# The q-k products of three attention cores: two float32r parts in the 64-row halves of TensorE in place of three bf16 parts

**Profiler page.** How to read it: one execution, slowest core, us unless ns; L and a number is a source line. 1 busy time by engine, 2 the same in 40 slices (tenths; PEclk the granted TensorE clock), 3 DMA queues, 4 the chain that set the end, 5 groups by cost and what they waited for, 6 DMA issues and landing times.

```text
span 1082.3 us, 20154 instructions
## 1 busy us (share of the span) xinstructions
PE 937.4 (87%) x7261; PEld 524.3 (48%) x7261; DVE 687.1 (63%) x1269; ACT 524.2 (48%) x1017; POOL 98.9 (9%) x115
## 2 busy tenths in 40 slices
PE   1898999998458899999999899467899999999988
PEld 0486666665433344443444577343343444443467
DVE  7974644545876876667764346767776866667152
ACT  1431445454131466665666544132356666666752
POOL 9600000001430000000000000022000000000010
PEclk9867999999675999999999989686799999999999
DMA  5320422110041301110010000006221111110001
GB/s 166 108 59 1 123 60 76 44 46 2 0 132 34 101 24 45 45 45 22 22 45 2 1 1 1 1 9 158 64 60 31 33 29 45 44 44 1 2 1 39
DMA packets 49685, 47.80 MB, mean 44 GB/s; under 512 B 8744, under 2 KB 43216, under 8 KB 49488
## 3 DMA queue, kind: packets, MB, share of 16 engines
q1 hardware_dynamic: 47744, 46.30, 15.6%
q10 hardware_dynamic: 1872, 0.55, 0.3%
HBM read 32.80 MB, written 13.63 MB: 43 GB/s over the span
## 4 chain that ended last, share of the span: by engine, by line
PE 69%; DVE 20%; ACT 5%; issue 4%; DMA 1%; POOL 1%; SPq 0%; DVEq 0%; ACTq 0%
PE pv_bank L461 17%; PE score_bank L441 13%; PE max_bank L403 12%; DVE neg_max L1077 10%; PE score_bank L445 5%; PE max_bank L407 4%; PE max_bank L655 2%; ACT probs L785 2%; PE score_bank L663 2%; PE max_bank L511 2%; DVE normed L1020 1%; PE score_bank L519 1%; DVE stats L996 1%; PE max_bank L534 1%; DVE qk_rest L1042 1%
## 5 line engine op out<-in xcount | busy, mean ns | idle before, releaser
L785 ACT ACTIVATE probs<-score_bank 128x512 f32<-128x512 f32 (+2 forms) x784 | 393.8, 554 | 310.9 <-PE score_bank L445 218.0
L1077 DVE TENSOR_REDUCE neg_max<-max_bank 128x4 f32<-128x1024 f32 (+7 forms) x416 | 417.8, 1046 | 167.5 <-PE max_bank L407 166.9
L403 PE MATMUL max_bank<-k_rows,q_rows 96*128 96x256 bf16 (+3 forms) x1024 | 263.9, 327 | 38.8 <-DVE neg_max L1077 29.6
L441 PE MATMUL score_bank<-q_rows,k_rows 98*128 98x512 bf16 (+3 forms) x1056 | 281.2, 313 | 8.1 <-ACT probs L785 6.3
L461 PE MATMUL pv_bank<-probs,v_group 128*32 128x512 f32 (+3 forms) x2112 | 206.7, 463 | 0.3
L441 PEld LDWEIGHTS score_bank<-q_rows,k_rows 98*128 98x128 bf16 x1056 | 99.5, 99 | 171.9 <-ACT probs L785 85.7
L403 PEld LDWEIGHTS max_bank<-k_rows,q_rows 96*128 96x128 bf16 x1024 | 92.3, 101 | 129.5 <-DVE neg_max L1077 74.5
L407 PE MATMUL max_bank<-causal_n,ident_b 128*128 128x128 bf16 x512 | 109.7, 228 | 0.0
L445 PE MATMUL score_bank<-causal_t,ident_b 128*128 128x128 bf16 x512 | 101.2, 223 | 0.0
L1441 POOL COPY v_group<-v_all 128x288 f32 (+1 forms) x24 | 11.7, 494 | 635.3 <-PE pv_bank L461 623.8
L407 PEld LDWEIGHTS max_bank<-causal_n,ident_b 128*128 128x128 bf16 x512 | 52.0, 102 | 34.5 <-issue 6.8
(11 more groups left out here) (260 smaller groups left out, 893.2 us busy)
## 6 DMA issues: line engine op xcount, KB each, us to landing
q_rows<-qk_parts SPq DMA_DIRECT2D x144, 96.0 KB
k_rows<-qk_parts SPq DMA_DIRECT2D x144, 96.0 KB
qk_parts<-qk_split SPq DMA_DIRECT2D x48, 256.0 KB, 3.6
b_qkv_w<-L_attn_b_w_qkv SPq DMA_DIRECT2D x1, 1536.0 KB, 10.3
x<-L_attn_a_x SPq DMA_DIRECT2D x2, 512.0 KB, 5.6
out<-x SPq DMA_DIRECT2D x4, 256.0 KB, 2.3
q_rows<-neg_max_rows SPq DMA_DIRECT2D x48, 8.0 KB
b_out_w<-L_attn_b_w_out SPq DMA_DIRECT2D x1, 512.0 KB, 11.3
```

Source lines behind the costliest of these rows:

```text
L403: mm = nc.tensor.matmul(bank[:, at + k:at + k + w], QA[par][0:MROW, qb // HQ, j, qb % HQ * P:(qb % HQ + 1) * P], KA[par][0:MROW, j, k0 + k ...
L441: mm = nc.tensor.matmul(bank[:, at:at + nq], KA[par][:, j, kb * P:(kb + 1) * P], QA[par][:, c, j, q0 - c * CH:q0 - c * CH + nq], start=u = ...
L785: nc.scalar.activation(PR[:, half + heads[0]:half + heads[0] + nh, 0:nq], st[n % ST_RING][:, 0:nh * nq].rearrange("p (h q) -> p h q", h=nh ...
L1077: v.tensor_reduce(nmax[:, heads[0]:heads[0] + nh, qb], src[:, :, 0:nk], AX.X, ALU.max, negate=True).then_inc(s.mfree, 1)
```

**Old kernel.**

- median of 3 runs: 1082.94 us (1081.7 to 1085.72)
- span of the profiled execution: 1082.3 us
- TensorE busy: 937.4 us, 87%
- TensorE weight loads: 524.3 us, 48%
- VectorE busy: 687.1 us, 63%
- ScalarE busy: 524.2 us, 48%
- share of the chain that ended last: TensorE 69%, VectorE 20%, ScalarE 5%
- q-k products for the maxima (line 403): x1024, 263.9 us
- q-k products for the exponentials (line 441): x1056, 281.2 us
- masks (lines 407 and 445): x1568
- values product (line 461): x2112 records, 206.7 us
- row maxima on VectorE (line 1077): x416, 417.8 us
- exponentials on ScalarE (line 785): x784, 393.8 us

**Task.**

```python
# x is (2, 1024, 128); 16 heads of 8 in each of the three attention cores
x = x + attn_a(layernorm(x))   # local window of 128 keys, mixed with a small latent attention
x = x + ffn(layernorm(x))      # causal attention over 1024 keys, then an expert layer
x = x + attn_b(layernorm(x))   # attention between channels, no core of the kind changed here
x = x + ffn(layernorm(x))      # the second causal attention

# the part that is changed, local and causal alike:
scores = jnp.einsum('bhqd,bhkd->bhqk', q, k) / np.sqrt(8)
scores = jnp.where(allowed, scores, NEG)
out = jnp.einsum('bhqk,bhkd->bhqd', softmax(scores), v)
```

**Patch.** q and k are kept as two float32r parts. A head takes 32 rows (two parts of q by two parts of k, eight each) and sits in the lower or upper 64 rows of the array; heads 0 and 1 of a group lie in rows 0 to 63, heads 2 and 3 in rows 64 to 127. Matmuls of a pair, one of each half, are issued one behind the other and write different banks. A mask is now added by two matmuls of 64 rows for each head, one for each half of the identity. A tile for the maxima holds at most 512 keys of each head; the maxima of rows with more keys come in two pieces that are combined. The stationary tile of the values product has 12 columns, not 32. The row maxima are stored by four small transfers for each half of a group in place of one, and rows are loaded by eight transfers in place of six.

```diff
-VW = 32
-PARTS = 3
-TERMS = PARTS * PARTS * HD
-MROW = 96
+VW = 12
+HALF = 64
+DROW = 4 * HD
+MROW = DROW + 1
 ROWS = MROW + 2
-KBLK = 5
+BLKS = 3
...
-        per = 1 if nk > 512 else 2 if nk > 256 else 4
-        for j in range(0, G, per):
-            maxes.append((qb, tuple(range(j, j + per)), k0, nk))
-    tiles = [[(j,) if s[3] > 256 else (j, j + 1) for j in range(0, G, 1 if s[3] > 256 else 2)]
-             for s in steps]
+        lo = max(0, (qb - 1) * P) if local else 0
+        end = (qb + 1) * P
+        for piece, k0 in enumerate(range(lo, end, 512)):
+            nk = min(512, end - k0)
+            for pairs in (((0, 1),) if nk <= 256 else ((0,), (1,))):
+                maxes.append((qb, pairs, k0, nk, piece, k0 + nk == end))
+    tiles = [[(0,), (2,), (1,), (3,)] if s[3] > 256 else [(0, 1), (2, 3)] for s in steps]
...
-        QKP = sb("qk_split", [P, 2, PARTS, B * S], BF16)
-        rest = sb("qk_rest", [P, 2, CH])
-        QA = [sb(f"q_rows{i}", [ROWS, S // CH, G, CH], BF16) for i in range(2)]
-        KA = [sb(f"k_rows{i}", [ROWS, G, S], BF16) for i in range(2)]
+        QKP = sb("qk_split", [P, 2, 2, B * S], F32R)
+        QA = [sb(f"q_rows{i}", [P, S // CH, 2, CH], F32R) for i in range(2)]
+        KA = [sb(f"k_rows{i}", [P, 2, S], F32R) for i in range(2)]
         VALL = sb("v_all", [P, B * H, TPB, HD + 1])
         VST = [sb(f"v_group{i}", [P, G, TPB, VW]) for i in range(2)]
         PR = sb("probs", [P, 2 * G, CH])
         UT = sb("pv_t", [P, GROUPS * S])
-        nmax = sb("neg_max", [P, G, TPB])
         HQ = TPB // 2
-        nmax2 = sb("neg_max_parts", [P, 2, P // (G * HQ), G, HQ], BF16)
-        nrow = [sb(f"neg_max_rows{i}", [2 * G * HQ, P], BF16) for i in range(2)]
+        nmax = sb("neg_max", [P, 2, 2, G, HQ])
+        nboth = sb("neg_max_whole", [P, G, HQ])
+        nrow = [sb(f"neg_max_rows{i}", [G * HQ, 2, P], F32R) for i in range(2)]
...
+            def add_masks(outs, mask, at):
+
+                for half in range(2):
+                    for h2, out in outs:
+                        rows = slice(h2 * HALF, (h2 + 1) * HALF)
+                        mm = nc.tensor.matmul(out, ide[rows, half, :], mask[rows, half, at], start=False,
+                                              stop=half == 1, skip_group_check=True)
+                return mm
+
             def max_tile(par, n, base):
 
-                qb, heads, k0, nk = plan.maxes[n]
+                qb, pairs, k0, nk, _, diagonal = plan.maxes[n]
                 slot = plan.slot[n]
                 bank = mx[slot % MAX_RING]
                 pe.wait_ge(s.mfree, base + slot + 1)
-                stride = 1024 // len(heads)
-                for u, j in enumerate(heads):
-                    at = u * stride
-                    for k in range(0, nk, 512):
-                        w = min(512, nk - k)
-                        mm = nc.tensor.matmul(bank[:, at + k:at + k + w], QA[par][0:MROW, qb // HQ, j, qb % HQ * P:(qb % HQ + 1) * P],
-                                              KA[par][0:MROW, j, k0 + k:k0 + k + w], start=(at + k) % 512 == 0,
-                                              stop=False, skip_group_check=True)
+                for u, p in enumerate(pairs):
+                    for h2 in range(2):
+                        rows, at = slice(h2 * HALF, h2 * HALF + MROW), h2 * 512 + u * nk
+                        mm = nc.tensor.matmul(bank[:, at:at + nk],
+                                              QA[par][rows, qb // HQ, p, qb % HQ * P:(qb % HQ + 1) * P],
+                                              KA[par][rows, p, k0:k0 + nk], start=u == 0, stop=not diagonal,
+                                              skip_group_check=True)
+                if diagonal:
                     m = nk if plan.local else P
-                    mm = nc.tensor.matmul(bank[:, at + nk - m:at + nk], idb[:, :],
-                                          mask_n[:, mask_n.shape[1] - m:], start=False, stop=True,
-                                          skip_group_check=True)
+                    for u, p in enumerate(pairs):
+                        outs = [(h2, bank[:, h2 * 512 + (u + 1) * nk - m:h2 * 512 + (u + 1) * nk]) for h2 in range(2)]
+                        mm = add_masks(outs, mask_n, slice(mask_n.shape[2] - m, mask_n.shape[2]))
...
-            def score_tile(par, k, m, base, group):
+            def score_pair(par, k, m, base, group):
 
                 c, kb, q0, nq, _, _, mask = plan.steps[k]
                 n = sum(len(t) for t in plan.tiles[:k]) + m
                 if k in (0, plan.chunk) and m == 0:
-                    pe.wait_ge(s.rows[k > 0], (group + 1) * 16)
-                bank = st[n % ST_RING]
-                pe.wait_ge(s.exp, base + plan.before(n) + 1 + ST_RING)
-                for u, j in enumerate(plan.tiles[k][m]):
-                    at = u * nq
-                    mm = nc.tensor.matmul(bank[:, at:at + nq], KA[par][:, j, kb * P:(kb + 1) * P],
-                                          QA[par][:, c, j, q0 - c * CH:q0 - c * CH + nq], start=u == 0, stop=mask is None,
-                                          skip_group_check=True)
-                    if mask is not None:
-                        mm = nc.tensor.matmul(bank[:, at:at + mask[1]], idb[:, :],
-                                              mask_t[:, mask[0]:mask[0] + mask[1]], start=False, stop=True,
-                                              skip_group_check=True)
-                mm.then_inc(s.sfull, 1)
+                    pe.wait_ge(s.rows[k > 0], (group + 1) * ROWD * 16)
+                outs = []
+                for h2 in range(2):
+                    bank = st[(n + h2) % ST_RING]
+                    pe.wait_ge(s.exp, base + plan.before(n + h2) + 1 + ST_RING)
+                    rows = slice(h2 * HALF, h2 * HALF + ROWS)
+                    for u, j in enumerate(plan.tiles[k][m + h2]):
+                        mm = nc.tensor.matmul(bank[:, u * nq:(u + 1) * nq], KA[par][rows, j % 2, kb * P:(kb + 1) * P],
+                                              QA[par][rows, c, j % 2, q0 - c * CH:q0 - c * CH + nq], start=u == 0,
+                                              stop=mask is None, skip_group_check=True)
+                    if mask is None:
+                        mm.then_inc(s.sfull, 1)
+                    outs.append(bank)
+                if mask is not None:
+                    at, w = mask
+                    for half in range(2):
+                        for h2 in range(2):
+                            rows = slice(h2 * HALF, (h2 + 1) * HALF)
+                            for u in range(len(plan.tiles[k][m])):
+                                mm = nc.tensor.matmul(outs[h2][:, u * nq:u * nq + w], ide[rows, half, :],
+                                                      mask_t[rows, half, at:at + w], start=False, stop=half == 1,
+                                                      skip_group_check=True)
+                            if half == 1:
+                                mm.then_inc(s.sfull, 1)
...
-                    mm = nc.tensor.matmul(pv[j * VW:(j + 1) * VW, at:at + nq], VST[par][:, j, kb, :],
+                    mm = nc.tensor.matmul(pv[j * 32:j * 32 + VW, at:at + nq], VST[par][:, j, kb, :],
...
-                        for m in range(tiles):
-                            part = slice(len(events) * m // tiles, len(events) * (m + 1) // tiles)
+                        for m in range(0, tiles, 2):
+                            part = slice(len(events) * m // tiles, len(events) * (m + 2) // tiles)
                             ring_events(events[part], nxt, group + 1, (i + (1 + par)) * LOADS)
-                            if m == ST_RING:
+                            if m == 2:
                                 values(par, k, group * nt, group)
-                            score_tile(to[0], to[1], m, to[2], to[3])
-                        if tiles <= ST_RING:
+                            score_pair(to[0], to[1], m, to[2], to[3])
+                        if tiles <= 2:
...
-                            v.tensor_tensor(rest[:, w, :], bank, QKP[:, w, 0, at], ALU.subtract).then_inc(s_dempty, 1)
+                            v.tensor_tensor(QKP[:, w, 1, at], bank, QKF[:, w, 0, at], ALU.subtract).then_inc(s_dempty, 1)
                         else:
-                            v.scalar_tensor_tensor(out=rest[:, w, :], in0=bank, scalar=bias[:, w:w + 1],
-                                                   in1=QKP[:, w, 0, at], op0=ALU.add, op1=ALU.subtract).then_inc(s_dempty, 1)
-                        toD.settled(dve)
-                        link(v.tensor_copy(QKP[:, w, 1, at], rest[:, w, :]))
-                        v.tensor_tensor(QKP[:, w, 2, at], rest[:, w, :], QKP[:, w, 1, at], ALU.subtract).then_inc(s.parts, 1)
+                            v.scalar_tensor_tensor(out=QKP[:, w, 1, at], in0=bank, scalar=bias[:, w:w + 1],
```

(162 more changed lines are left out.)

1 line of the change is left out of this document (removed).

**Forecast.** The prediction took TensorE to bound the attention cores. From 1083 us it took off 149 for the q-k stream, added 71 for the masks and took off 5 for the split: 1000 us, range 925 to 1100.

**Outcome.** New time over old: 1.2388, so slower.

The changed kernel takes 1343.3 us (median of 4 runs, 1332.34 to 1349.85), the kernel before 1084.33 us beside it: a ratio of 1.2388, 95% interval [1.2327, 1.2449]. It is 259 us slower.

A forecast was written before the change was run, and what follows sets the result against it.

The forecast's parts named there:

- the first one: Attention cores: TensorE bounds the kernel, busy 95% at the full granted clock in both steady stretches; no size given.
- the sum of columns: Causal group's q-k products: 36,864 columns, 15.4 us at 2.4 GHz; local group's: 15,360, 6.4 us.
- Half the stream of the q-k products: Attention cores: two heads side by side save 7.7 us a causal, 3.2 a local group, 149 us in all.
- VectorE leaves room: Causal cores: VectorE needs 23.5 us a group of about 33 us, so it leaves room.
- Each mask as two half-height matmuls: Attention cores: 64 more weight loads a causal group, half exposed, lose 3.2 us a group; 71 us in all.
- The 2.5 us for a local group: Local core: loss per group from the added mask weight loads, about 2.5 us, part of the 71 us.
- Splitting q and k by one VectorE pass, not three: Split of q and k: one VectorE pass for three gives some 5 us.
- The small row stores: Stores of the row maxima: four small ones instead of one are hidden behind other tiles, no cost.
- The other side: q-k products: float32r takes two passes or loads run serially; 1150 us at worst, about 1110 partly hidden; slower 0.24.

**Why the prediction was wrong.**

The forecast was 1000 us, range 925 to 1100; the kernel takes 1343.3 us. The step that failed is the first one, that TensorE stays at its full granted clock. The forecast read 95% busy at 1.00 from the causal stretches before and carried the 1.00 over to the sum of columns without asking what held it there. The few rows of the q-k products took it away.

- **Main cause.** In the causal cores after the change the granted clock is 0.50 (1.2 GHz) while TensorE is busy 98% of the time, and a group of four heads takes 51 us instead of 33. When only the rows of the q-k products were raised, from 33 and 35 in each half to 62 and 64, with zeros in the added rows of q, the clock went to 1.00 and the kernel from 1343 to 1112.8 us: 230 of the 259 us lost. In the other direction, the kernel before with only its q-k products cut from 96 and 98 rows to 33 and 34 (which leaves out part of their sums), all in bf16 and unpaired, fell to 0.50 and took 1768.5 us. The Trainium skill, "TensorE: Matmul & The Clock Gate", What's actually happening, says that the clock is halved by default and that activity releases it, by how busy the engine has recently been. The trace agrees on the two levels. It doesn't agree that a busy engine is enough: TensorE was 98 and 100% busy at 0.50, and the measurement decides. Nor do few rows bring the clock down everywhere: the local core of the changed kernel kept 1.00 (180 to 240 us) with 33 and 35 rows in each half, while that of the cut bf16 kernel fell to 0.50. What tells these two apart, and how the chip counts activity, no run here shows.
- **The narrower values product** (12 weight columns a head instead of 32), which the forecast didn't look at, is a lesser part: with the 32 columns put back alone the changed kernel took 1255.9 and 1306.9 us in two runs, with a clock that swung between its levels, but the 12 columns made alone in the kernel before changed nothing (1082.2 us, ratio 0.9984), and on top of the raised rows the 32 columns gave nothing either (1120.5 us beside 1112.8).
- **Half the stream of the q-k products, 149 us saved, 7.7 us of a causal group.** The mechanism is right, the size is not, even where the clock stayed up. With the clock at 1.00 two matmuls of 512 columns took 0.32 us as a float32r pair and 0.24 us as a bf16 pair, against 0.43 us one after the other before. A float32r weight load takes 184 ns, a bf16 one 94, about the difference between the pairs. The kernel with the raised rows took 1112.8 us with float32r operands and 1068.6 us with bf16 ones, which drop the lower bits of q and k. So even at full clock the change with float32r is some 30 us slower than the kernel before (ratio 1.0307, [1.0199, 1.0414], two runs), while pairs in bf16 are 1.3% faster. And what the stream saved didn't all reach the time: by the sum a causal group goes from 33 us to 28.5, measured were 33.7 us with float32r and 31.3 with bf16. In 100 us of the bf16 kernel TensorE waited 9.2 us for VectorE's row maxima, 3.3 us before. The forecast had said that VectorE leaves room, from its busy time alone. The Trainium skill, "TensorE: Matmul & The Clock Gate", Weight-path perf modes — Fast Weight Load (FWL) and DoubleRow, says that the fast weight load is on for 128 weights and any type but FP32; the two loads, 184 and 94 ns, agree with it if float32r counts as FP32 there.
- **Each mask as two half-height matmuls, 71 us given back.** They didn't cost that in the causal cores: four half-height masks took 0.10 us together, two full ones before 0.12. Loads in the two halves overlap: four took 0.12 us together. (The 2.5 us for a local group had no working: half of 98 ns exposed for each new load, as taken for a causal group, gives 3.3 us for its 68.) The forecast feared the loads of the wrong matmuls: those of the masks, and not those of q and k.
- **Splitting q and k by one VectorE pass, not three, 5 us saved.** It doesn't show in the sum. With the raised rows 57.9 and 130.7 us passed from the last values product of one core to the first q-k product of the next, 60.5 and 132.8 before; but then the first values product came 24.9 us later, 23.2 and 22.3 before. At the start of each core 32 row loads issued 0.46 us apart (318.49 to 333.29 us) replace 24 at 0.42 us (315.27 to 325.43 us before), and TensorE now waits for transfers, which it hardly did before. The waits of the kernel with the raised rows (us in total, times, longest):

```profile
PE max_bank L413 <- DMA k_rows<-qk_parts: 22.0, 11, 3.4
...
PE score_bank L455 <- DMA q_rows<-neg_max_rows: 8.6, 4, 3.5
```

- **The small row stores, "hidden behind other tiles".** The second of these rows shows that they weren't always: 8.6 us in four waits, where TensorE's matmuls waited 1.2 us, once, before.
- **Where the 30 us are.** Nearly all in the causal cores: from the first q-k product to the last values product they took 306 and 303 us in the profiled execution with the raised rows and float32r, 289 and 288 before, and 285 and 281 with the raised rows and bf16. The bf16 kernel has the same transfers and waits longer for them (29.6 and 9.5 us where the two rows above have 22.0 and 8.6). So the type of the operands accounts for more than the 30 us. What the transfers cost alone no run shows.
- **The other side.** The forecast named 1150 us at the worst (its own 1083 + 71 is 1154), from a float32r that needs two passes or loads that run one after the other. Neither happened: a float32r pair of 512 columns took as little as 0.24 us, and two loads of a pair 0.19 us together. The slow case came by the clock, which was in no term of the sum and in no rival.

**What to carry to other kernels.**

Before you cut the rows (or columns) of TensorE's matmuls, put a term for the clock in the sum: read the granted clock of the stretch, and price the whole stretch at 1.2 GHz as a rival. Everything on TensorE pays it, also the matmuls that weren't touched. If the clock falls, rows of zeros up to the array's half can bring it back; here they cost no time (a late local group, at full clock either way, took 20.8 us with and without them). And price a packed pair by its stream plus the weight loads of its type: a pair of float32r mostly won a quarter here, one of bf16 nearly half. Then ask what TensorE will wait for once it is faster: of a causal group's 33 us the bf16 pairs saved only 1.7.

**What was not expected of the hardware.**

- TensorE at 1.2 GHz almost without pause: busy 494 of 495 us (560 to 1055 us) and 499 of 500 us (1210 to 1710 us) at a mean clock of 0.52, with bf16 q-k products of 33 and 34 rows beside full-height masks and values products.
- Rows of zeros (ones on the other operand) were enough: in the causal cores they brought the clock from 0.50 to 1.00, and 230 us back.
- The local core of the changed kernel kept the full clock (1.00 from 180 to 240 us) with the same few rows as its causal cores.
- The same edit, 12 weight columns instead of 32, costs nothing beside q-k products of 96 rows and shows beside those of 33: with 32 columns the clock swung between 0.50 and 1.00 in one causal core.
- A float32r load of 64 x 128 weights takes 184 ns at full clock, a bf16 one 94 ns; at half clock the float32r loads of 35 rows averaged 305 ns.
- A float32r pair of 512 columns took 0.24 us at its best, as little as a bf16 one.
